# Gated expert rows written straight to token order, and seven sequences of attention ahead of the experts instead of six

## The diff under test

A row that is sent to the slots carries two more values, the row of a token-ordered array to which its result belongs and its gate. In the expert stage GpSimd copies both values out of the loaded tile, VectorE adds the bias and, in a second operation, multiplies with the gate, and GpSimd writes the 128 rows by one indexed DMA to `rows_y`, which holds all first choices in token order and then all second ones. Empty slots are tagged with a row behind the real ones. After the experts, SyncE reads both halves back by plain DMAs, one pair a sequence, and GpSimd adds them, so the fetches by index and the gating on ScalarE and VectorE are gone. The slot tiles are loaded into four buffers instead of two. Attention for seven sequences runs ahead of the experts and only sequence 7 after them, and in the second layer the front part of sequence 0 is no longer spread over the last sequence's attention but largely follows it.

```diff
+ROW = P + 2
+FILL = 9
+TOKENS = NT * P
...
-NB = NSEQ - 2
+NB = NSEQ - 1
...
-        XG = [sb(f"XG{u}", [P, P])[:] for u in range(2)]
+        XG = [sb(f"XG{q}", [P, ROW]) for q in range(WBUFS)]
+        DST = [sb(f"DST{q}", [P, 1], U32) for q in range(WBUFS)]
+        GSL = [sb(f"GSL{q}", [P, 1]) for q in range(WBUFS)]
+        YB = [sb(f"YB{u}", [P, P]) for u in range(2)]
...
-        slots_y = nc.dram_tensor("slots_y", [SLOTS, P], F32, kind="Internal").ap()
+        slots_x = nc.dram_tensor("slots_x", [SLOTS, ROW], F32, kind="Internal").ap()
+        rows_y = nc.dram_tensor("rows_y", [2 * TOKENS + FILL * P, P], F32, kind="Internal").ap()
...
-            def store_slots(j, u):
-                sp.dma_start(slots_y_t[:, bass.ds(j, 1), :], YO[u][:, None, :]).then_inc(c_st[u], 16)
-            def c_step(j, u, q, load=True):
-                if load:
-                    sp.wait_ge(c_h, j + 1)
-                    load_expert(j + WBUFS, q)
-                if not (isinstance(j, int) and j < 1):
-                    sp.wait_ge(c_yo, j)
-                    store_slots(j - 1, 1 - u)
+            def c_step(j, q):
+                sp.wait_ge(c_h, j + 1)
+                load_expert(j + WBUFS, q)
             for j in range(WBUFS):
-                c_step(j, j % 2, j)
+                c_step(j, j)
             with sp.Fori(1, C_ROUNDS) as i:
                 for q in range(WBUFS):
-                    c_step(i * WBUFS + q, q % 2, q)
-            for j in range(C_ROUNDS * WBUFS, SLOT_TILES):
-                c_step(j, j % 2, j % WBUFS, load=j + WBUFS < SLOT_TILES)
-            sp.wait_ge(c_yo, SLOT_TILES)
-            store_slots(SLOT_TILES - 1, (SLOT_TILES - 1) % 2)
+                    c_step(i * WBUFS + q, q)
+            for j in range(C_ROUNDS * WBUFS, SLOT_TILES - WBUFS):
+                c_step(j, j % WBUFS)
             for u in range(2):
                 sp.wait_ge(c_st[u], 16 * stores(u))
+            for b in range(NSEQ):
+                for k, y in ((0, Y0), (1, Y1)):
+                    sp.dma_start(y[:, b * TPS:(b + 1) * TPS, :], rows_y_t[:, k, b * TPS:(b + 1) * TPS, :]
+                                 ).then_inc(d_gat[b], 16)
+            for b in range(NSEQ):
+                sp.wait_ge(d_gat[b], 16 * 2)
+                sp.sem_inc(d_got, 1)
...
-            for n in range(NT):
-                for k in range(2):
-                    if 2 * n + k and (2 * n + k) % SCAT_BURST == 0:
-                        pool.wait_ge(scat, 16 * (2 * n + k))
+            out_rows = [0]
+            def send_rows(k, group):
+                for n in range(group * SCAT_BURST, (group + 1) * SCAT_BURST):
                     pool.indirect_dma_start(
                         out=slots_x, out_offset=bass.IndirectOffsetOnAxis(ap=SLOT[:, k, n:n + 1], axis=0),
-                        in_=XN[:, n, :], in_offset=None).then_inc(scat, 16)
+                        in_=XR[:, n, :], in_offset=None).then_inc(scat, 16)
+                    out_rows[0] += 1
+            def landed():
+                pool.wait_ge(scat, 16 * out_rows[0])
+            def second_tags(group):
+                tiles = slice(group * SCAT_BURST, (group + 1) * SCAT_BURST)
+                pool.tensor_copy(XR[:, tiles, P:], TAG[:, 1, tiles, :]).then_inc(tagged, 1)
+            pool.wait_ge(tagged, 1)
+            for group in range(0, NT // SCAT_BURST, 2):
+                send_rows(0, group)
+                landed()
+                send_rows(0, group + 1)
+                second_tags(group)
+                landed()
+                pool.wait_ge(tagged, group + 2)
+                send_rows(1, group)
+                second_tags(group + 1)
+                landed()
+                pool.wait_ge(tagged, group + 3)
+                send_rows(1, group + 1)
+                landed()
...
-            for u in range(2):
-                pool.wait_ge(c_st[u], 16 * stores(u))
-            pool.wait_ge(c_yo, SLOT_TILES)
+            def c_tags(j, q):
+                pool.wait_ge(c_ld[q], (j - q) * 4 + 16)
+                if j >= WBUFS:
+                    pool.wait_ge(c_yo, j - (WBUFS - 1))
+                    pool.wait_ge(c_st[q % 2], (j - q % 2) * 8 - 16)
+                pool.tensor_copy(DST[q][:], XG[q][:, P:P + 1])
+                pool.tensor_copy(GSL[q][:], XG[q][:, P + 1:P + 2]).then_inc(c_tag, 1)
+            def c_send(j, q):
+                pool.wait_ge(c_yo, j + 1)
+                pool.wait_ge(c_tag, j + 1)
+                pool.indirect_dma_start(
+                    out=rows_y, out_offset=bass.IndirectOffsetOnAxis(ap=DST[q][:, 0:1], axis=0),
+                    in_=YO[q % 2][:], in_offset=None).then_inc(c_st[q % 2], 16)
+            def c_step(j, q, last=False):
+                if not last:
+                    c_tags(j + 2, (q + 2) % WBUFS)
+                c_send(j, q)
+            c_tags(0, 0)
+            c_tags(1, 1)
+            for j in range(SLOT_TILES):
+                c_step(j, j % WBUFS, last=j + 2 >= SLOT_TILES)
             pool.wait_ge(c_y, SLOT_TILES)
-            def gather(b, lo=0, hi=TPS):
-                for n in range(b * TPS + lo, b * TPS + hi):
-                    for k, y in ((0, Y0), (1, Y1)):
-                        pool.indirect_dma_start(
-                            out=y[:, n, :], out_offset=None, in_=slots_y,
-                            in_offset=bass.IndirectOffsetOnAxis(ap=SLOT[:, k, n:n + 1], axis=0)).then_inc(d_gat[b], 16)
...
-            def gathered(b):
-                pool.wait_ge(d_gat[b], 16 * 2 * TPS)
-                pool.sem_inc(d_got, 1)
+            def both(b):
+                tiles = slice(b * TPS, (b + 1) * TPS)
+                pool.wait_ge(d_got, b + 1)
+                pool.tensor_tensor(Y0[:, tiles, :], Y0[:, tiles, :], Y1[:, tiles, :], ALU.add).then_inc(d_mo, 1)
...
-            gather(0, 2, TPS)
-            gathered(0)
-            gather(1, 0, 2)
-            pool.wait_ge(d_gat[1], 16 * TPS)
+            both(0)
+            both(1)
             front(0)
-            gather(1, 2, TPS)
-            gathered(1)
             scales(0)
             front(1)
             scales(1)
             update(0)
-            gather(2)
+            both(2)
             for b in range(NSEQ):
                 rms(b)
                 if b + 2 < NSEQ:
-                    gathered(b + 2)
                     front(b + 2)
                 if b + 1 < NSEQ:
                     update(b + 1)
                 if b + 2 < NSEQ:
                     scales(b + 2)
                 if b + 3 < NSEQ:
-                    gather(b + 3)
+                    both(b + 3)
...
-                    if last and k == 5:
-                        d_turn(0)
-                    if last and k == 6:
-                        d_gates(0)
...
-            def c_turn(j, u):
-                pe.wait_ge(c_ld[u], (j - u) * 8 + 16)
+            def c_turn(j, q):
+                u = q % 2
+                pe.wait_ge(c_ld[q], (j - q) * 4 + 16)
                 if not (isinstance(j, int) and j < 2):
                     pe.wait_ge(c_xt, j - 1)
-                pe.transpose(B[7 * u][:, 0:P], XG[u], ident).then_inc(c_tr, 1)
+                pe.transpose(B[7 * u][:, 0:P], XG[q][:, 0:P], ident).then_inc(c_tr, 1)
...
-                    pe.wait_ge(c_yo, j - 1)
+                    pe.wait_ge(c_sum, j - 1)
...
-            attend(NB, 0, first=True)
-            attend(NB + 1, 1, last=True)
-            finish(NB + 1)
+            attend(NB, NB % 2, first=True, last=True)
+            finish(NB)
             pe.wait_ge(exp_done, NS * NSEQ)
             pe.wait_ge(pt_done, NS * NSEQ)
             pe.wait_ge(o_done, TPS * NSEQ)
+            d_turn(0)
+            d_gates(0)
...
+                    link(dve.reciprocal(GATE[0], SUME))
+                    link(dve.tensor_tensor(GATE[1], DIF, GATE[0], ALU.mult))
+                    dve.wait_ge(a_xn2, NSEQ)
+                    dve.wait_ge(a_tr, NSEQ)
+                    dve.tensor_copy(XR[:, :, P:], TAG[:, 0, :, :]).then_inc(tagged, 1)
...
-                    if isinstance(b, int) and b == NB:
+                    if last:
                         if k == 6:
-                            d_front1(0)
+                            d_early_gate(0)
                         if k == 7:
-                            d_early_gate(0)
-                    if last:
-                        if k == 2:
-                            d_front2(0)
-                        if k == 3:
-                            d_front1(1)
                             d_early_gate(1)
-                        if k == 4:
-                            d_front3(0)
-                        if k == 6:
-                            d_front2(1)
-                            d_local(0, 1)
-                        if k == 7:
-                            d_local(0, 2)
-                            d_decay(0)
...
-            def c_out(j, u, e):
+            def c_out(j, q, e):
+                u = q % 2
                 dve.wait_ge(c_y, j + 1)
```

(184 more changed lines are left out.)

21 lines of the change are left out of this document (6 added, 15 removed).

## What the kernel has to compute

```python
xn = layernorm(x)
s  = attention(xn)                       # causal, 2 query heads, 1 key/value head, RoPE, @ Wo.T
p, e = top_k(softmax(xn @ router.T), 2)  # 8 experts
m  = sum over the 2 experts k of a token:
       p[k] * ((gelu(xn @ wg[e].T + bg[e]) * (xn @ w1[e].T + b1[e])) @ w2[e].T + b2[e])
x  = x + s * silu(m)
# second layer, for every sequence
xn = layernorm(x); h = rmsnorm(xn) * n1
local = causal depthwise convolution of h over 7 taps
decay = clip(sigmoid(h @ Wdecay + bdecay), .05, .95); cum = cumprod(decay)
state = cumsum(sigmoid(h @ Wgate + bgate) * h / max(cum shifted, 1e-7)) * cum * scale
mixed = xn + concat(local, state, h @ Wk @ M.T @ Wmem * scale) @ Wc + bc
h2 = rmsnorm(mixed) * n2
ff = (silu(h2 @ Wg) * (h2 @ Wup)) @ Wdown
x  = x + (mixed + ff) * silu(tanh(xn @ three matrices + bias))
```

## The kernel as it stood

| | |
|---|---|
| measured time, median of 3 runs | 647.43 us (644.2 to 652.0) |
| profiled execution: its own time, its span | 646.75 us, 644.9 us |
| TensorE matmul busy | 559.0 us, 87% of the span |
| VectorE busy | 384.6 us, 60% |
| ScalarE busy | 267.8 us, 42% |
| GpSimd busy | 205.3 us, 32% |
| mean granted TensorE clock | 0.934 |

### Its profile

One profiled execution on the slowest core, in us unless ns is written; L12 is line 12 of the kernel. 1 busy time (PEld: TensorE's weight loads), 2 busy tenths in 40 slices (PEclk: granted clock), 3 DMA queues, 4 the chain that ended last, 5 costly groups with the idle time before them and its releaser, 6 DMA issues. The chain is left out here.

```text
span 644.9 us, 13192 instructions
## 1 busy us (share of the span) xinstructions
PE 559.0 (87%) x3235; PEld 410.7 (64%) x3236; DVE 384.6 (60%) x1141; ACT 267.8 (42%) x775; POOL 205.3 (32%) x254
## 2 busy tenths in 40 slices
PE   7987998885299999999999988589797888879986
PEld 4854666564199999999999966444344343443442
DVE  6898887664044444444444456476676866657733
ACT  4353554552144555445544545435233242323411
POOL 6300456666300000000000026464745647374100
PEclk9599999998589999999999999789988989798988
DMA  9910542111168888778878711000101011010000
GB/s 297 308 64 22 176 170 87 57 62 41 41 185 232 233 234 234 233 236 235 236 230 235 206 33 35 16 13 20 49 2 49 12 37 41 8 49 0 16 17 16
DMA packets 56010, 72.03 MB, mean 112 GB/s; under 512 B 7056, under 2 KB 42800, under 8 KB 55728
## 3 DMA queue, kind: packets, MB, share of 16 engines
q1 hardware_dynamic: 41664, 58.67, 30.6%
q0 software_dynamic: 4096, 8.40, 4.2%
q10 hardware_dynamic: 10224, 4.66, 2.5%
HBM read 54.01 MB, written 15.60 MB: 108 GB/s over the span
## 5 line engine op out<-in xcount | busy, mean ns | idle before, releaser
L1132 DVE SCALAR_TENSOR_TENSOR AR<-bank,B1T,AR 128x128 f32<-128x128 f32 x284 | 80.0, 345 | 108.5 <-ACT AR L1482 103.3
L1482 ACT ACTIVATE AR<-bank,BGT 128x128 f32<-128x128 f32 x284 | 80.9, 368 | 59.5 <-PE bank L726 59.5
L472 POOL DMA_INDIRECT XN<-slots_y,SLOT x32 | 32.4, 1014 | 219.5 <-DMA slots_y<-YO 209.0
L455 POOL DMA_INDIRECT slots_x<-XN,SLOT x64 | 62.0, 969 | 84.9 <-DVE TEXP L1017 41.2
L726 PE MATMUL bank<-AR,WGE 128*128 128x128 f32 x568 | 77.1, 280 | 0.2 <-ACT AR L1475 0.2
L734 PE MATMUL bank<-AR,WGE 128*128 128x128 f32 x568 | 75.9, 277 | 0.0
L743 PE MATMUL bank<-W2E,AR 128*128 x568 | 75.1, 275 | 0.5 <-DVE AR L1132 0.5
L726 PEld LDWEIGHTS bank<-AR,WGE 128*128 128x128 f32 x568 | 70.7, 196 | 0.9 <-issue 0.6
L734 PEld LDWEIGHTS bank<-AR,WGE 128*128 128x128 f32 x568 | 70.0, 194 | 0.0
L743 PEld LDWEIGHTS bank<-W2E,AR 128*128 128x128 f32 x568 | 69.1, 192 | 0.7 <-issue 0.7
L636 PE MATMUL bank<-AR 128*128 128x128 f32 x320 | 49.2, 286 | 20.5 <-ACT AR L1401 19.4
(11 more groups left out here) (180 smaller groups left out, 950.4 us busy)
## 6 DMA issues: line engine op xcount, KB each, us to landing
WGE<-in_wgu SPq DMA_DIRECT2D x71, 512.0 KB, 5.1
XG<-slots_x ACTq DMA_DIRECT2D x71, 64.0 KB, 4.6
slots_y<-YO SPq DMA_DIRECT2D x71, 64.0 KB, 4.2
slots_x<-W1E SPq DMA_DIRECT2D x7, 576.0 KB, 6.6
X<-in_x SPq DMA_DIRECT2D x8, 256.0 KB, 4.7
AR<-XNT SPq DMA_DIRECT2D x8, 256.0 KB
W2E<-in_w SPq DMA_DIRECT2D x1, 2048.0 KB
out<-X SPq DMA_DIRECT2D x8, 256.0 KB
```

What stands on the lines that cost most here:

```text
L455: pool.indirect_dma_start(out=slots_x, out_offset=bass.IndirectOffsetOnAxis(ap=SLOT[:, k, n:n + 1], axis=0), in_=XN[:, n, :], in_offset=No ...
L472: pool.indirect_dma_start(out=y[:, n, :], out_offset=None, in_=slots_y, in_offset=bass.IndirectOffsetOnAxis(ap=SLOT[:, k, n:n + 1], axis=0 ...
L1132: s = dve.scalar_tensor_tensor(out=HT[u][:, c, :], in0=B[3 + u][:, c * P:(c + 1) * P], scalar=B1T[:, bass.ds(e, 1), c], in1=ZB[u][:, c, :] ...
L1482: act.activation(ZB[u][:, c, :], B[1 + u][:, c * P:(c + 1) * P], ACT.Gelu, bias=BGT[:, bass.ds(e, 1), c]).then_inc(c_gelu, 1)
```

## A guess before measuring

Three stages with different limits: ScalarE waiting for indexed rows ahead, TensorE bounding the experts, fetches delaying the second layer. 647.4 - 17 behind the experts - 10 second layer + 2 experts - 2 clock is about 620 us, range 604 to 638.

## On the chip

The edit saved 3.0% of the run time.

The kernel after the change takes 629.40 us (median of 4 runs, 624.81 to 631.59), the kernel before 647.88 (644.2 to 652.0): a ratio of 0.9704, 95% interval 0.9624 to 0.9784, or 18.5 us faster. The profiled execution is the fastest of the four, 624.81 us with a span of 622.5 us, so a sum over the two traces comes to 22.4 us and not to 18.5.

What follows compares the result with a forecast made beforehand.

Steps and rivals of the forecast that it cites:

- a seventh sequence fits into the hole ahead of the experts: Ahead of the experts: a seventh sequence, about 16 us undisturbed, fits almost wholly where TensorE waits, once for 18.7 us.
- the few microseconds allowed: Start of the experts: at most a few microseconds later than before, with the seventh sequence ahead.
- the expert stage is bound by TensorE, with 0 to 5 us for the added work: Expert stage: TensorE busy for all of 120 us, so added VectorE and GpSimd work fits under 2.85 us tiles; 0 to 5 us.
- the rival with stores that hold up the tiles: Expert stage: late indexed stores cost 0.6 us on each of 71 tiles, 43 us, giving 663; slower by over 1%: 0.07.
- The 2 us added for the work: Expert stage: the sum's term for the added VectorE operation and indexed send, plus 2 us.
- the 2 us taken off for a better clock at the start: Start of the experts: the sum's term for the clock there, minus 2 us.
- 52 us behind the experts become 34 to 36, a gain of 17: From about 377 us to the first convolution: 52 us with two sequences become 34 to 36 with one, gaining 17.
- Its two parts: Behind the experts: one sequence, 15 us, then the exposed front of sequence 0, 18 to 20 us.
- the second layer gains 10 us: Steady second layer: eight fetch issues a step leave GpSimd, and gating work leaves VectorE and ScalarE; 10 us gained.
- The wait for the power, 13.8 us: Second layer: TensorE waits 13.8 us, five times, behind GpSimd's small power operation delayed by fetch issues; most should go.
- a second source: Second layer: gating work taken off VectorE and ScalarE, counted within the 10 us gain without its own size.

## Review

### Why the prediction was right in its direction, and where its sum was off

The main cause of the gain is that eight fetches by index a step left GpSimd in the second layer. With them put back into the kernel after, for data that nobody uses, it took 650.31 us instead of 629.40, as much as before the change (648.21 beside it), and seven steps of the second layer took 193.6 us instead of 169.6. They occupy GpSimd for some 10 us (489.65 to 499.75 us in one step), right ahead of the small power operation of the RMS norm, for which TensorE then waits up to 3.9 us. With tags, gated stores and read-back alone, and still six sequences ahead of the experts, the kernel took 626.76 us: that half of the change carries the whole measured gain.

- **That a seventh sequence fits into the hole ahead of the experts: right.** TensorE's idle time there went from 18.5 to 9.1 us. The experts began 6.8 us later in the trace, more than the few microseconds allowed, and the sum had no term for it. Half of that is a later start of the row sends (66.81 instead of 63.38 us). It cannot be put down to the change as a whole: over the eight traces the sends start at 63.38 to 69.56 us, latest in the two with a granted clock of 0.50 between 14 and 40 us (68.96 and 69.56 us; it is 0.68 in the trace before and 0.63 in the one after), and three kernels whose first stage is the same code spread from 65.48 to 68.96 us. The rest is mostly the sends, 109.9 instead of 107.1 us with the wider rows.
- **That the expert stage is bound by TensorE, with 0 to 5 us for the added work: right, at zero.** It took 202.5 us against 203.0, and between 201.7 and 202.6 in the traces of the six experiments, so the rival with stores that hold up the tiles did not come about. The 2 us added for the work and the 2 us taken off for a better clock at the start both came to nothing. The clock around the start of the stage was at 0.50, the 1.2 GHz level, in both traces (172 to 176 us before, 178 to 182 us after).
- **That 52 us behind the experts become 34 to 36, a gain of 17: this is the step that failed.** Measured as the forecast did, from the end of the experts to the first convolution product, it was 51.1 us before and 37.7 after, 13.4 gained; to the first state product, 55.0 and 42.4. Its two parts were both off, in opposite directions, and that the sum comes near is luck. The last sequence took 23.7 us and not 15: the prediction took the read-back to be there in time and never priced SyncE's order. All sixteen DMAs are issued before the first "landed" is passed on, so the first sum began 13.3 us after the first issue and TensorE stood for 6.14 us; from 397 us to the end of the sequence its granted clock was 0.59. The front of sequence 0 took 14.0 us and not 18 to 20. With the first two pairs signalled before the other twelve DMAs are issued, the first sum began after 4.05 us, the last sequence took 16.3 us and its front 14.6, and the kernel took 619.87 us. The Trainium skill (DMA: Bandwidth & Descriptors, section "Anatomy of one DMA — SWDGE (gpsimd) path") says that DMA engines do not wait on semaphores and that any such wait happens on the issuing sequencer before it dispatches. The trace of that run agrees: SyncE's wait for the first two pairs held its fifth issue back to 390.97 us, 4.2 us behind the end of the fourth.
- **A gain from the order of the sequences was taken as sure; as shipped it shows none.** The 17 us were credited to moving one sequence. With the new stores and read-back and six ahead the kernel took 626.76 us, with seven 629.40. The seventh is worth 9.2 us only with the early signal (629.11 with six, 619.87 with seven). Without the new stores and read-back it gained nothing: 651.46 and 659.63 us against 649.08. In the trace of the second of these the last sequence and the front behind it stood for the fetches, 55.6 us behind the experts, as long as with two sequences.
- **That the second layer gains 10 us: right in kind, too small, and the clock was left out.** Seven steps went from 184.9 to 169.6 us, 15.3. Only 7.3 us of it are less idle time of TensorE; the other 8.0 are the same products done at a granted clock of 0.99 instead of 0.94. The gain also nets out a loss, since with six sequences ahead and the new stores the steps take 164.8: new stores and read-back in place of fetches and gating are worth 20.1 us with six ahead, and 23.9 with seven (193.5 against 169.6). The wait for the power, 13.8 us, was taken as the measure of it. With half of the fetches moved behind that operation, TensorE's products waited 1.3 us for it instead of 10.4 and the kernel slowed to 657.21: ScalarE then waited for the landed rows, and TensorE 28.2 us for ScalarE. The gating work on VectorE and ScalarE was named as a second source; its own price was not separated. It is not needed for the loss, as the fetches alone brought all of it back.

The terms missed on both sides. The trace sums to 6.8 us lost ahead of the experts, 0.5 gained in them, 12.6 behind them, 15.3 in the seven steps and 0.8 in the rest, 22.4 in all, where the forecast had 27; the timed runs give 18.5, as the profiled execution was 4.6 us faster than the median and that of the kernel before only 1.1 us. The measured 629.40 us lies inside the range of 604 to 638, nearer to its slow end than the 620 given as likeliest.

### What to carry to other kernels

Count what an engine's DMA issues keep it from doing, not only whether the engine looks idle: 10 us of fetches by index in a 26 us step, on an engine that was a third busy, set the pace, and moving half of them only moved the wait. Put an index on the side of a transfer whose stage has room, here the store in a stage that TensorE bounds, so that the read in the tight stage can be plain. When one engine both issues DMAs and passes on that they have landed, have it pass on the first ones before it issues the rest; and before work is moved off the end of a stage, ask what that work was hiding. Add to the price of TensorE's idle time what the clock does to the products around it: in the seven steps here 8.0 us beside 7.3.

### What was unexpected of the hardware

Filling the slot array with rows of 520 bytes took about twice as long as with rows of 512. The DMA issues of before and after, with KB each and median us from issue to landing:

```profile
slots_x<-W1E SPq DMA_DIRECT2D x7, 576.0 KB, 6.6
```

```profile
slots_x<-W1E SPq DMA_DIRECT2D x7, 585.0 KB, 13.5
```

It is 1.6% more data and 6.6 to 7.2 us in the three kernels with 512-byte rows against 12.4 to 13.5 in the five with 520-byte rows. The Trainium skill (DMA: Bandwidth & Descriptors, section "How a descriptor splits into AXI transactions") says that a descriptor which does not start on a 256-byte boundary is read from the boundary below, and that the bytes before its start are fetched unused and still cost time on the bus. At a pitch of 520 bytes most rows start off such a boundary, but here they are written, and whether the same holds for writes no run here shows. Reading them back shows no such cost: the loads of one slot tile land in 4.6 us before and 4.1 after (median). Whether the start of the rows or their length doubled the time of the fill was not tried with another pitch. It cost little here, as the row sends waited for the routing and not for the fill.

SyncE's own issues also grew longer while earlier ones were in flight, in the kernel after from 0.38 us for the first of the sixteen read-back DMAs to as much as 1.57 us, 13.2 us for all of them.
